# A pipelined convolution, attention and expert kernel: the last product of the fourth expert chunk and its addition run within the first pair of the next body

### What is the reference?

```python
logits = tokens @ router_w.T
probs = softmax(logits)
rw, re = top_k(probs, 2)              # two of eight experts
rw = rw / sum(rw)
combine[token, re] = rw
out = tokens
for e in range(8):
    h = gelu(tokens @ w1[e] + b1[e])  # 64 -> 64
    out = out + combine[:, e:e+1] * (h @ w2[e] + b2[e])
```

### Which lines change?

A fourth image is handed to the bodies of TensorE and VectorE, the one that `m` was a body earlier (`left`). TensorE leaves the last second product of chunk 3 of that image until after the hidden product and the spread of step 1 of the next body's chunk 0. VectorE adds the chunk ahead of step 2 of that chunk, before `scale_rows(a, 3)` and after `scale_rows(a, 2)`. Steps 0 and 1 of chunk 0 get the wait for hg_ready that the other steps have. After the last body both are done by themselves.

```diff
+def pipeline_late(body):
+
+    for it in range(-1, B + 1):
+        body(image(it + 1), image(it), image(it - 1), image(it - 2))
...
-            def body(c, a, m):
+            def body(c, a, m, left):
...
-                between = {1: when(a, lambda: scale_rows(a, 2)), 2: when(a, lambda: scale_rows(a, 3))}
+                between = {1: when(a, lambda: scale_rows(a, 2)),
+                           2: lambda: (add_experts(left, NCK - 1), when(a, scale_rows, a, 3)())}
...
-                add_experts(m, 3)
-
-            pipeline(body)
+
+            pipeline_late(body)
+            add_experts(image(B - 1), NCK - 1)
...
-                    if ck > 0 or j >= 2:
-
-                        pe.wait_ge(hg_ready, (m.n * NCK + ck) * 2 * NP + j - 1)
+                    wait(pe, hg_ready, (m.n * NCK + ck) * 2 * NP + j - 1)
...
-                        second(m, before, NP - 1)
+                        second(*before, NP - 1)
...
-                experts(m, 0, between)
+                experts(m, 0, between, before=(left, NCK - 1) if left is not None else None)
...
-                experts(m, 2, {3: when(a, attention_out, a, first), 5: when(a, attention_out, a, last)}, before=1)
+                experts(m, 2, {3: when(a, attention_out, a, first), 5: when(a, attention_out, a, last)}, before=(m, 1))
...
-                finish(m, 3)
...
-            pipeline(body)
+            pipeline_late(body)
+            finish(image(B - 1), NCK - 1)
```

### What does the profiler show before the change?

One profiled execution on the slowest core, in us unless ns is written; L12 is line 12 of the kernel. 1 busy time (PEld: TensorE's weight loads), 2 busy tenths in 40 slices (PEclk: granted clock), 3 DMA queues, 4 the chain that ended last, 5 costly groups with the idle time before them and its releaser, 6 DMA issues.

```text
span 792.6 us, 17364 instructions
## 1 busy us (share of the span) xinstructions
PE 663.0 (84%) x7032; PEld 409.7 (52%) x7032; DVE 501.4 (63%) x1178; ACT 425.9 (54%) x761; POOL 242.4 (31%) x382
## 2 busy tenths in 40 slices
PE   0766796799889997899889997999889988994695
PEld 0444564465546554556546554556546554653342
DVE  6655256675677567765767576765787567355653
ACT  1233463665566656566466545676466556654442
POOL 1142523332351424243241325152343235022000
PEclk9985698799999999999989999999999999996798
DMA  6350205010501214120500232120511000100001
GB/s 178 88 125 1 45 7 124 1 33 13 122 8 43 44 39 93 41 45 3 128 21 22 45 77 53 41 45 6 125 41 29 18 7 2 43 1 1 19 24 41
DMA packets 6511, 36.48 MB, mean 46 GB/s; under 512 B 1248, under 2 KB 1824, under 8 KB 5536
## 3 DMA queue, kind: packets, MB, share of 16 engines
q1 hardware_dynamic: 5152, 28.96, 16.3%
q0 software_dynamic: 1280, 6.42, 3.5%
HBM read 21.19 MB, written 6.42 MB: 35 GB/s over the span
## 4 chain that ended last, share of the span: by engine, by line
PE 56%; DVE 18%; ACT 12%; POOL 6%; issue 5%; DMA 2%; SPq 0%; DVEq 0%; ACTq 0%; POOLq 0%
PE pz L1301 9%; PE py L1281 6%; PE pt L1156 5%; PE pc L1281 5%; PE pc L1110 4%; PE pc L1144 4%; ACT split L565 4%; PE pt L1071 3%; PE pb L1207 2%; DVE hg L980 2%; DVE ss L830 2%; ACT L607 2%; PE pc L1308 2%; PE pt L1247 2%; ACT hid L607 2%
## 5 line engine op out<-in xcount | busy, mean ns | idle before, releaser
L607 ACT ACTIVATE hid<-pz 128x392 f32<-128x392 f32 x256 | 126.3, 500 | 114.5 <-PE pz L1301 113.3
L1301 PE MATMUL pz<-split,w 128*128 128x392 f16 x512 | 132.2, 341 | 32.5 <-DVE hg L980 25.2
L457 POOL TENSOR_TENSOR split_tok<-xln,split_tok 98x512 f16<-98x512 f32 x64 | 78.0, 1244 | 132.1 <-ACT split_tok L556 132.1
L980 DVE TENSOR_TENSOR hg<-pb,hid 128x392 f32<-128x392 f32 x128 | 72.2, 564 | 49.9 <-ACT hid L607 47.4
L438 POOL TENSOR_TENSOR xp<-xf,xp 64x784 f16<-64x784 f32 x30 | 48.1, 1633 | 148.4 <-ACT xp L514 148.4
L980 DVE TENSOR_TENSOR hg<-pc,hid 128x392 f32<-128x392 f32 x128 | 72.0, 563 | 28.0 <-ACT hid L607 27.7
L1301 PEld LDWEIGHTS pz<-split,w 128*128 128x128 f16 x512 | 36.6, 100 | 88.5 <-DVE hg L980 57.1
L450 POOL TENSOR_TENSOR res<-res,cg 128x392 f32<-128x392 f32 x32 | 31.5, 1015 | 110.4 <-DVE cg L920 110.4
L1281 PE MATMUL pc<-hg,all 128*64 128x392 f32 x256 | 57.7, 531 | 8.4 <-DVE hg L980 8.4
L575 ACT ACTIVATE expk<-pt 98x512 f32<-98x512 f32 x64 | 37.4, 597 | 49.1 <-PE pt L1156 49.1
L835 DVE TENSOR_TENSOR xln<-xc,root 98x504 f32<-98x504 f32 x64 | 48.8, 798 | 21.5 <-POOL root L477 21.3
(11 more groups left out here) (213 smaller groups left out, 1239.3 us busy)
## 6 DMA issues: line engine op xcount, KB each, us to landing
xf<-in_x SPq DMA_DIRECT2D x14, 784.0 KB, 8.1
res<-in_x SPq DMA_DIRECT2D x16, 392.0 KB, 11.1
out_y<-t POOLq DMA_DIRECT2D x16, 392.0 KB, 4.4
xs<-xp SPq DMA_DIRECT2D x8, 420.5 KB, 3.9
xs<-xp SPq DMA_DIRECT2D x8, 413.2 KB, 5.4
zsh<-zt SPq DMA_DIRECT2D x72, 12.7 KB
all<-in_pack SPq DMA_DIRECT2D x1, 907.5 KB, 10.0
xf<-in_x SPq DMA_DIRECT2D x2, 448.0 KB, 6.1
```

The source lines that it names most:

```text
L457: g.tensor_tensor(split_tok[:, t, C:P], xln[:, t, :], split_tok[:, t, 0:C], ALU.subtract).then_inc(done, 1)
L607: s.activation(hid[j % 2][:], pz[j % 2][:, 0:CK], ACT.Gelu, scale=1.0 / (TS * WS)).then_inc(h_act, 1)
L980: v.tensor_tensor(hg[j % 4][:], pw[j % 2][:, 0:CK], hid[j % 2][:], ALU.mult).then_inc(hg_ready, 1)
L1301: last = mm(pz[j % 2][:, 0:CK], w1_16[:, part, p, :], split2[m.par][:, o:o + CK], start=(part == 0), stop=(part == 1))
```

### How fast was the old version?

| what | value |
|---|---|
| time, median of 3 runs (lowest, highest) | 793.64 us (789.62 to 794.49) |
| profiled execution: its own time | 794.34 us |
| profiled execution: its span | 792.6 us |
| mean granted clock of TensorE | 0.938 of full speed |
| TensorE busy | 663.0 us (84%) |
| VectorE busy | 501.4 us (63%) |
| ScalarE busy | 425.9 us (54%) |
| GpSimd busy | 242.4 us (31%) |
| hg products, VectorE line 980, 256 of them | 144.2 us busy |
| additions, VectorE line 966, 32 of them | 0.56 us each |
| granted clock, 577 to 580 us | 1.00 |
| granted clock, 403.5 to 406.5 us and 406.5 to 409.5 us | 0.50 and 0.50 |
| granted clock, 493 to 496 us | 0.57 |

### What was predicted before the run?

A chain between engines bounds body ends, with GpSimd's roots holding the four full-clock ends at 0 us gain. Two low-clock ends and the last give 2 x 1.3 + 1, near 3.5 us (0.4%): 790.5 us, between 786 and 796.

### What happened to the run time?

The edit saved 0.53% of the run time.

| | before | after |
|---|---|---|
| time, median (lowest, highest) of 10 runs each | 791.15 us (789.62 to 794.49) | 787.89 us (785.59 to 789.59) |
| ratio of the times | | 0.9947, 95% interval 0.9931 to 0.9962 |
| profiled execution: its own time | 794.34 us | 788.64 us |
| profiled execution: its span | 792.6 us | 786.9 us |
| mean granted clock of TensorE | 0.938 | 0.946 |

The kernel became 0.53% faster by the ratio, and 3.3 us, or 0.4%, by the two medians; both lie within the interval. Two later comparisons of the same pair gave 0.9954 (0.9933 to 0.9975) and 0.9963 (0.9948 to 0.9978). The profiled pair differs by 5.7 us of span, more than the medians, so part of that difference belongs to these two executions alone.

The account below looks back on a forecast made before the run.

Parts of the forecast that it names:

- low-clock term: Two body ends with TensorE near half clock: some 1.3 us gained each, entered in the sum as 2 x 1.3.
- The hole at the body's end is filled and the first gelu and hg product come 1.5 to 2 us earlier: Seven body ends: TensorE's hole is filled; first hidden product, gelu and first hg come some 1.5 to 2 us earlier.
- At the full clock nothing of it arrives, since the scaling waits for GpSimd's root chain, and the scaling gains 0.2 us at most: Four full-clock ends: scale_rows(a, 2) needs GpSimd's last root step, so scaling gains 0.2 us at most; put at 0 us each.
- The two ends near half clock gain 1.3 us each, because the body's first hg product was late there, well behind the roots: Two ends near half clock: hg 0 came at 407.54, well behind the roots; some 1.3 us gained each.
- The last end gains about 1 us: Last body end: it has no scaling and gains about 1 us.
- The strongest way to the other side: Six ends: VectorE late 0.6 us, TensorE's waits costing clock some 1 us each; near 803 us; slower by over 1%: 0.08.

### Why was the prediction right, and where one of its steps was not?

In what follows, an hg product is VectorE's product of the gelu and the routing weight, a body is one round of the pipeline, and "an end" is the stretch from the last but one hg product of a body to the key maximum of the next, behind the six bodies that carry all three images.

The forecast was 790.5 us, a gain of 0.4% made at the two low-clock ends and the last one. Measured were 787.89 us and a gain of 0.53%. The main cause, and the largest term in the traces: TensorE no longer stands idle for 1.3 us at a body's end, and its clock no longer falls there. In three traces with the old order (two of the kernel before, one of it with a shorter chain of roots) the lower clock cost 3.3, 1.3 and 3.3 us over the six ends, 2.7 us on average (an undisturbed end takes 13.56 us, the disturbed ones took 14.88 to 15.58 us), and it appeared at no end of the three traces of the changed kernel. Filling the idle time with useless products, with the old order kept, took 3.0 us off by itself (788.96 against 791.96 us).

That the size of the gain was met owes something to luck. Its low-clock term, 2 x 1.3 us, was read from one trace as if every execution had two such ends. The three traces with the old order had two, one and two, and each such end cost 1.3 to 2.0 us, which on average comes to nearly the same 2.7 us. The absolute number started from a median of three executions, 793.64 us, while ten gave 791.15 us.

- **The hole at the body's end is filled and the first gelu and hg product come 1.5 to 2 us earlier.** Right: 1.69 us from the last but one hg product of the old body to the first of the new one, in place of 3.33 us.
- **At the full clock nothing of it arrives, since the scaling waits for GpSimd's root chain, and the scaling gains 0.2 us at most.** Right, and shown: VectorE now waits 1.32 us for the root, the scaling begins 3.58 us behind the last but one hg product of the old body in place of 3.81 us, and each such end gained 0.06 us. With four of the twelve root steps left out the changed kernel's ends fell to 12.37 us, 1.13 us less, while those of the kernel before kept their 13.56 us. The addition that now stands behind the wait makes the third hg product of the body 0.18 us later (5.72 us behind the last but one of the old body in place of 5.54 us), but VectorE now goes through the key maxima behind it without a gap, and by the fifth product it is 0.06 us ahead again (8.59 against 8.65 us).
- **The two ends near half clock gain 1.3 us each, because the body's first hg product was late there, well behind the roots.** Here the step failed in its reason and its size. The forecast took the low clock as given and let the new order run better under it. What the runs showed in its place is that the low clock went away: those two ends gained 2.06 and 1.38 us, 3.4 us in place of 2.6 us, and they are not fixed places. Another execution of the same kernel had the drop at one end alone, and putting the idle time back into the new order brought it back at two (14.20 and 14.29 us against 13.50 us).
- **The last end gains about 1 us.** Right but for the size: from the last but one hg product ahead of the last body to the last but one of all it took 34.69 us and takes 33.88 us, 0.81 us less. With the change made at this end alone it took the same 33.88 us.
- **The strongest way to the other side: VectorE late at six ends, and TensorE's new waits costing it the clock more often, near 803 us.** It did not come. VectorE was late by 0.18 us at one product and early again by the fifth; TensorE's new waits are there (0.42 and 0.75 us), but shorter than the 1.32 us that is gone, and the clock stayed at 1.00 at 18 of 18 ends of the changed kernel.

By the traces the gain should be 2.7 + 6 x 0.06 + 0.81, or 3.8 us; three comparisons measured 0.53%, 0.46% and 0.37%, which of 791 us is 4.2, 3.6 and 2.9 us. What stays open is a finer split. The kernel before with the useless products at six ends and the change at the last end alone should have matched the changed one but for 0.4 us, and came out 1.6 us slower by the medians (789.05 against 787.48 us) and 1.2 us by the means, so a further gain from the order of work at the six ends is not excluded. The changed kernel with its idle time back was only 0.9 us slower by the medians (789.54 against 788.66 us). Each of these differences is about as wide as its uncertainty.

The mean granted clock of all executions gives a smaller share for the clock, as an estimate. It was 0.9473 in 32 executions of the changed kernel and 0.9448 in 55 of the kernel before, 0.0025 apart. In the two profiled executions 0.008 of this mean (0.946 against 0.938) went with 3.4 us lost at the ends and 1.4 us in the first body, so 0.0025 is worth some 1.5 us. With 6 x 0.06 and 0.81 us that makes 2.7 us, at the low side of the three comparisons. So the clock's share is 1 to 3 us and not known more closely. That the idle time lets the clock fall is shown, by taking it away and by putting it back; that this share is most of the gain is likely and not shown.

The Trainium skill, in the page "Perfetto Trace Analysis", section "Matmul Optimizations", says that the matmul engine "dynamically scales power based on utilization" and asks for products back to back in batches. The traces agree: the clock fell from 1.00 to 0.50 behind 1.0 and 1.3 us of idleness with 1.5 us of work between them, and stayed at 1.00 where the second of them was filled. The page "TensorE: Matmul & The Clock Gate" of the Trainium skill, section "A second HAM failure mode: psum-queue depth-cycling", describes a kernel whose frequent small idle times between groups of products make the clock swing between its two levels. The ends with the idle time agree in this: the clock swung at 7 of 24 of them. Here the idle time is a wait for VectorE's last hg product of the body.

### What carries over to other kernels?

Ahead of moving work out of a wait, look for the second chain that ends at the same place: here the roots ended 0.26 us before the scaling began, so 1.6 us won on one path became 0.06 us, and only with the other chain cut too did the change pay at these ends (it was then worth 1.3% in place of 0.5%). A stretch of lowered clock in one trace is not a fixed cost of that place: compare the same stretch across bodies and across executions, ask which idle time precedes it, and count the clock that a filled hole keeps as a term of its own. Work without any use in an idle stretch is a quick way to measure that term by itself.

### What did the runs show of the hardware that was not expected?

Idle stretches of TensorE as short as 1.0 and 1.3 us, with 1.5 us of work between them, came ahead of a fall of the clock to its lower level, but only at some of otherwise equal ends (7 of 24), and once fallen it cost 1.3 to 2.0 us at an end of the old order and 0.7 to 0.8 us at one of the new order with the idle time put back. With the longer of the two stretches cut to 0.4 us or filled, it fell at none of 36. The mean granted clock of whole executions says the same: 0.941 or lower in 17 of 73 with this idle time and in 1 of 55 without. Apart from this the engines repeat an end very closely: 13.49 or 13.50 us at eighteen of eighteen ends in three executions.
